# Rounds of four on two engines, eight row buffers, no rounding for small items and bounded scatter-adds in a routed expert stage

**Profiler page.** One profiled execution on the slowest core, in us unless ns is written; L12 is line 12 of the kernel. 1 busy time (PEld: TensorE's weight loads), 2 busy tenths in 40 slices (PEclk: granted clock), 3 DMA queues, 4 the chain that ended last, 5 costly groups with the idle time before them and its releaser, 6 DMA issues. The chain is left out here.

```text
span 1344.0 us, 33401 instructions
## 1 busy us (share of the span) xinstructions
PE 1217.0 (91%) x10066; PEld 892.0 (66%) x10067; DVE 734.4 (55%) x1594; ACT 591.7 (44%) x1176; POOL 397.1 (30%) x312
## 2 busy tenths in 40 slices
PE   7999999999999999999998998979899896989870
PEld 5888787887877878877863455646566564656540
DVE  5445756757566576665576563554445454545520
ACT  2453333433434344243421464665456654556530
POOL 0001030020300202002033255555455545546530
PEclk9999999999999999999999998999899998999995
DMA  7631210102102020010113788998799989889943
GB/s 235 256 122 34 66 35 27 58 18 66 35 9 76 18 66 23 14 58 27 49 64 105 245 283 253 297 299 251 222 313 278 314 249 303 256 268 291 284 100 66
DMA packets 68773, 202.65 MB, mean 151 GB/s; under 512 B 16127, under 2 KB 23295, under 8 KB 58512
## 3 DMA queue, kind: packets, MB, share of 16 engines
q1 hardware_dynamic: 44736, 160.30, 33.3%
q0 software_dynamic: 23888, 40.60, 15.0%
HBM read 177.85 MB, written 33.23 MB: 157 GB/s over the span
## 5 line engine op out<-in xcount | busy, mean ns | idle before, releaser
L462 POOL TENSOR_TENSOR rstd<-vep,half 128x1 f32<-128x1 f32 x32 | 20.8, 649 | 543.8 <-DVE vep L639 543.8
L992 PE MATMUL bank<-ch,wkh 128*128 128x256 f32 x512 | 158.0, 309 | 4.5 <-DVE prob L764 2.6
L564 ACT ACTIVATE kt<-bank,colb 128x256 f32<-128x256 f32 x128 | 60.7, 474 | 222.2 <-PE bank L994 222.2
L1407 POOL DMA_INDIRECT xg<-xn_rows,ig x95 | 120.7, 1270 | 102.3 <-issue 56.3
L1569 DVE TENSOR_TENSOR gul<-wgu,guh 128x2048 fp32r<-128x2048 f32 x54 | 123.9, 2294 | 42.3 <-ACT guh L1484 42.3
L994 PE MATMUL bank<-ch,wkl 128*128 128x256 f32 x512 | 145.5, 284 | 0.0
L993 PE MATMUL bank<-cl,wkh 128*128 128x256 f32 x512 | 145.5, 284 | 0.0
L1715 PE MATMUL ebank<-guh,xth 128*128 128x512 f32 x264 | 112.6, 426 | 4.9 <-issue 3.9
L1008 PE MATMUL bank<-wvh,ch 128*128 128x512 f32 x256 | 108.6, 424 | 0.0
L1717 PE MATMUL ebank<-guh,xtl 128*128 128x512 f32 x264 | 107.7, 408 | 0.0
L992 PEld LDWEIGHTS bank<-ch,wkh 128*128 128x128 f32 x512 | 98.4, 192 | 13.9 <-issue 11.9
(11 more groups left out here) (275 smaller groups left out, 2575.7 us busy)
## 6 DMA issues: line engine op xcount, KB each, us to landing
wgu<-in_egu SPq DMA_DIRECT2D x54, 1024.0 KB, 8.5
wd<-in_edn SPq DMA_DIRECT2D x54, 512.0 KB, 6.4
sgu<-in_egu SPq DMA_DIRECT2D x17, 1024.0 KB, 8.9
craw<-in_ctx SPq DMA_DIRECT2D x32, 514.0 KB, 3.3
sdn<-in_edn SPq DMA_DIRECT2D x17, 512.0 KB
wqkv<-in_wqkv SPq DMA_DIRECT2D x1, 3072.0 KB, 18.4
second_sums<-x1b SPq DMA_DIRECT2D x9, 256.0 KB, 4.4
xa<-in_x SPq DMA_DIRECT2D x8, 256.0 KB, 2.8
```

The costliest lines, as they stand in the source:

```text
L992: mm(out, wkh[:, c, w], h[:, c, :], start=c == 0, stop=False)
L1407: nc.gpsimd.indirect_dma_start(tile.xg[item.xq][:, :], None, d.xn, bass.IndirectOffsetOnAxis(ig[item.q][:, tile.half:tile.half + 1], 0), b ...
```

**Timings so far.**

- median of 3 runs: 1354.09 us (1352.13 to 1357.38)
- the profiled execution: 1345.71 us, span 1344.0 us
- TensorE matmul busy: 1217.0 us, 91%
- VectorE / ACT / GpSimd busy: 734.4 / 591.7 / 397.1 us
- mean granted TensorE clock: 0.967
- weight loads in the expert stage: 71 of 1024 KB and 71 of 512 KB

**Task.**

```python
scores = sigmoid(x @ gate_w.T)                  # 64 experts
topw, topi = top_k(scores, 8)
topw = topw / topw.sum(-1, keepdims=True)
# each expert e, for the tokens that chose it (at most 512):
g = silu(x_e @ expert_wg[e].T)                  # 512 -> 256
u = x_e @ expert_wu[e].T
y_e = (g * u) @ expert_wd[e].T                  # 256 -> 512
out = shared(x) + sum over the 8 experts of topw * y
```

**Change tried.** Row buffers per half go from four to eight and gathers from four to six items ahead. VectorE and ACT take rounds of four items, as TensorE did; where a round's place in a ring of eight is needed, ACT and TensorE branch between two buffers, and VectorE computes the address. For items whose first tile is small, ACT and VectorE copy one element where they rounded and subtracted the whole weight matrix. Each scatter-add gets a bound, so that slots whose row number lies beyond the tokens are left out.

```diff
-NX, NW, NY = 4, 4, 8
-AHEAD = 4
+NX, NW, NY = 8, 4, 8
+AHEAD = 6
...
                     nc.gpsimd.indirect_dma_start(sums[item.par], rows, tile.ys[item.q][:, :], None,
-                                                 compute_op=ALU.add).then_inc(s_added[item.par], 16)
+                                                 bounds_check=T - 1, oob_is_err=False, compute_op=ALU.add).then_inc(s_added[item.par], 16)
...
+                def into(ys):
+                    nc.scalar.activation(ys[:, :], y_ps[tile.half][:, :], ACT.Copy,
+                                         scale=tg[:, :, :, :, :].rearrange("p v r e w -> p (v r e) w")[:, bass.ds(item.col(tile.half), 1), 1]).then_inc(tile.s["y_ready"], 1)
...
+                with act.If(((item.i + U) & (U - 1)) < UPE):
+                    into(tile.ys[item.k % UPE])
+                with act.Else():
+                    into(tile.ys[item.k % UPE + UPE])
...
-                its = items(act, it, part - 1, 7, TAB2)
+                its = items(act, it, part - 1, 7, TAB2, UPE)
...
-                        high_gu(its[k + 2].w, its[k + 2].par, its[k + 2].wturn)
+                        act.wait_ge(s_wgu[its[k + 2].w], (its[k + 2].wturn + 1) * 16)
+                        act.sem_inc(tick, 1)
+                        with act.If(its[k + 2].valid < TABLE + 1):
+                            high_gu(its[k + 2].w, its[k + 2].par, its[k + 2].wturn)
+                        with act.Else():
+                            nc.scalar.copy(guh[its[k + 2].par][0:1, 0, 0:1], wgu[its[k + 2].w][0:1, 0, 0:1]).then_inc(s_w["gu_high"], 1)
...
-            rounds(act, n, part_of)
+            rounds(act, n, part_of, UPE)
...
-                its = items(dve, it, part - 1, 7, TAB2)
-                its.update(items(dve, it, part + 6, AHEAD - 2, TAB2))
+                its = items(dve, it, part - 1, 7, TAB2, UPE)
+                its.update(items(dve, it, part + AHEAD, 4, TAB2, UPE))
...
-                        low_gu(its[k + 2].i, its[k + 2].w, its[k + 2].par)
-
-            rounds(dve, n, part_of)
+                        dve.wait_ge(s_w["gu_high"], its[k + 2].i + (BIAS + 1))
+                        dve.sem_inc(tick, 1)
+                        with dve.If(its[k + 2].valid < TABLE + 1):
+                            low_gu(its[k + 2].i, its[k + 2].w, its[k + 2].par)
+                        with dve.Else():
+                            V.tensor_copy(gul[its[k + 2].par][0:1, 0, 0:1], wgu[its[k + 2].w][0:1, 0, 0:1]).then_inc(s_w["gu_low"], 1)
+
+            rounds(dve, n, part_of, UPE)
...
+                    q = item.k % UPE
+                    with pe.If((item.i & (NX - 1)) < UPE):
+                        turn_rows(item, tile, q)
+                    with pe.Else():
+                        turn_rows(item, tile, q + UPE)
```

More of the change, by code:

```diff
@@ L1239, in stage_b @@
         guh = [sb(f"guh{i}", [P, DC, 2 * I], F32R) for i in range(2)]
-        igs = sb("ig", [P, U, 2], I32)
-        ig, ia = [igs[:, i, :] for i in range(U)], [sb(f"ia{i}", [P, 2], I32) for i in range(U)]
+        igs, ias = sb("ig", [P, U, 2], I32), sb("ia", [P, U, 2], I32)
+        ig, ia = [igs[:, i, :] for i in range(U)], [ias[:, i, :] for i in range(U)]
         last_slot = d.picked[:, 0:2, :].rearrange("p f e -> p (f e)").rearrange("p (e w) -> p e w", w=2)
@@ L1287, in __init__ @@
                 self.k, self.par, self.q, self.w = k, k % 2, k % U, k % NW
-                self.xq, self.turn, self.wturn = k % NX, (u // NX) * it + k // NX, (u // NW) * it + k // NW
+                self.wturn = (u // NW) * it + k // NW
+                self.turn = None if k < 0 else self.i // NX if type(it) is int else self.i >> 3
                 self.valid, self.two, cb, self.more = values
@@ L1405, in gather @@
             def gather(item, tile):
-                nc.gpsimd.indirect_dma_start(tile.xg[item.xq][:, :], None, d.xn,
+                nc.gpsimd.indirect_dma_start(tile.xg[item.q][:, :], None, d.xn,
                                              bass.IndirectOffsetOnAxis(ig[item.q][:, tile.half:tile.half + 1], 0),
-                                             bounds_check=T - 1, oob_is_err=False).then_inc(tile.s_g[item.xq], 16)
+                                             bounds_check=T - 1, oob_is_err=False).then_inc(tile.s_g[item.q], 16)
             def scatter(item, tile):
@@ L1423, in scatter @@
                     nc.gpsimd.indirect_dma_start(sums[item.par], rows, tile.ys[item.q][:, :], None,
-                                                 compute_op=ALU.add).then_inc(s_added[item.par], 16)
+                                                 bounds_check=T - 1, oob_is_err=False, compute_op=ALU.add).then_inc(s_added[item.par], 16)
                 with pool.Else():
                     nc.gpsimd.indirect_dma_start(half_rows[item.par], rows, tile.ys[item.q][:, 0:D // 2], None,
-                                                 compute_op=ALU.add).then_inc(s_added[item.par], 16)
+                                                 bounds_check=2 * T - 1, oob_is_err=False, compute_op=ALU.add).then_inc(s_added[item.par], 16)
             for j in range(EARLY, K):
@@ L1490, in weigh @@
                 act.sem_inc(tick, 1)
-                nc.scalar.activation(tile.ys[item.q][:, :], y_ps[tile.half][:, :], ACT.Copy,
-                                     scale=tg[:, :, :, :, :].rearrange("p v r e w -> p (v r e) w")[:, bass.ds(item.col(tile.half), 1), 1]).then_inc(tile.s["y_ready"], 1)
+                with act.If(((item.i + U) & (U - 1)) < UPE):
+                    into(tile.ys[item.k % UPE])
+                with act.Else():
+                    into(tile.ys[item.k % UPE + UPE])
             def shared_xt(j):
@@ L1579, in low_x, with slot @@
                     V.tensor_copy(tile.xtf[item.par][:, :, :], turned[:, :, 0:HALF]).then_inc(tile.s["xT_low"], 1)
+            def slot(table, item, first, n):
+                at = nc.s_assert_within(((item.i + U) & (U - 1)) * 2 + first, 0, 2 * U - 1, skip_runtime_bounds_check_because="masked")
+                return table[:, :, :].rearrange("p q h -> p (q h)")[:, bass.ds(at, n)]
             def gather_rows(item):
                 first = nc.s_assert_within((item.more & (TABLE - 1)) - E, 0, (NR - 1) * E - 1, skip_runtime_bounds_check_because="only used where the item is valid")
-                V.tensor_copy(ig[item.q][:, :], src[:, :, :].rearrange("p r e -> p (r e)")[:, bass.ds(first, 2, E)]).then_inc(s_ig, 1)
+                V.tensor_copy(slot(igs, item, 0, 2), src[:, :, :].rearrange("p r e -> p (r e)")[:, bass.ds(first, 2, E)]).then_inc(s_ig, 1)
             def scatter_rows(item):
@@ L1590, in scatter_rows @@
                 for half in range(2):
-                    ins = V.tensor_copy(ia[item.q][:, half:half + 1], dst[:, :, :, :].rearrange("p v r e -> p (v r e)")[:, bass.ds(item.col(half), 1)])
+                    ins = V.tensor_copy(slot(ias, item, half, 1), dst[:, :, :, :].rearrange("p v r e -> p (v r e)")[:, bass.ds(item.col(half), 1)])
                 ins.then_inc(s_ia, 1)
@@ L1717, in split_mm, with turn_rows @@
                 return mm(out, al[:, c, :], bh[:, c, :], start=False, stop=c == n - 1)
+            def turn_rows(item, tile, q):
+                pe.wait_ge(tile.s_g[q], ((item.turn if tile.half == 0 else item.cbq) + 1) * 16)
+                for c in range(DC):
+                    last = tr(xt_ps[tile.half][:, c * P:(c + 1) * P], tile.xg[q][:, c * P:(c + 1) * P], ident)
+                last.then_inc(tile.s["xT"], 1)
             def turn_x(item, tile):
-                pe.wait_ge(tile.s_g[item.xq], ((item.turn if tile.half == 0 else item.cbq) + 1) * 16)
                 done(pe, tile, "xT_low", item, 1)
-                for c in range(DC):
-                    last = tr(xt_ps[tile.half][:, c * P:(c + 1) * P], tile.xg[item.xq][:, c * P:(c + 1) * P], ident)
-                last.then_inc(tile.s["xT"], 1)
+                if type(item.i) is int:
+                    turn_rows(item, tile, item.q)
+                else:
+                    q = item.k % UPE
[3 more added lines that the diff above has]
+                        turn_rows(item, tile, q + UPE)
             def turn_h(item, tile):
```

**Forecast.** TensorE does most of the expert stage's work and waits mainly for VectorE's h. Gains of 24 (h), 6 (gathered rows), 2 (small items) and 2 (skipped slots) less 6 (costs) give 28 us: 1326 us, range 1303 to 1350.

**Effect.** Faster: a run takes 3.1% less time than it did.

The changed kernel takes 1312.34 us (median of 4 runs, 1309.59 to 1314.24) against 1353.67 us before: ratio 0.9689, 95% interval 0.9662 to 0.9716. The profiled execution of before took 1345.71 us, some 8 us under the median of its kernel, and that of after 1314.24 us; so the two traces, with spans of 1344.0 and 1312.5 us, differ by 31.5 us and not by 41.

What follows compares the result with a forecast made beforehand.

Steps and rivals of the forecast that it cites:

- the price of jumping over a long body: VectorE's 6.35 us gap at its loop's turn: jumping back over the unrolled eight; with fours, some 1 to 2 us.
- that of loading table entries: VectorE's 1.00 us gap in the middle of the unrolled eight, read as the price of loading table entries.
- TensorE's waits for h: Expert stage: with VectorE in rounds of four, 24 of TensorE's 29.6 us of waiting for VectorE's h go.
- The opposing case: VectorE's jump costs 6.35 us whatever the body, TensorE's 29.6 us double: about 1379 us; chance of slower by over 0.5%: 0.14.
- Gathered rows: TensorE's 9.3 us of waiting for gathered rows: eight buffers and six items ahead take 6 us of it.
- Costs of branches: New branches on TensorE, ACT and VectorE, larger preparation and TensorE's own turns: together perhaps 6 us back.
- a gain of 2 us: Scatter-adds: skipped empty slots relieve the DMA queues, 2 us gained.

**Why the prediction was right in its direction, and where its sum was wrong.**

The main cause of the gain is VectorE's loop of four items in place of eight. With that alone, all else as before, the kernel took 1294.28 us, ratio 0.9584, where the whole change measured 1312.34 us, ratio 0.9689; with VectorE alone put back to eight in the changed kernel it took 1358.84 us, ratio 1.0067. The shorter loop gained in two ways: VectorE no longer waits for code at each turn, and its empty rounds behind the last item no longer hold up the end.

**Why the turn was dear.** The forecast read the 6.35 us gap where VectorE's loop of eight turned back as the price of jumping over a long body, and the 1.00 us gap in the middle as that of loading table entries. The jump was the larger part of it, but not the whole. At that turn the chain of work of before has these pieces (start, us; DVEq is VectorE's sequencer, and L1302 loads table entries):

```profile
940.32 5.31 issue
...
945.93 1.87 DVEq L1302
...
947.92 0.59 DVEq L1302
```

The wait of 5.31 us stands right behind the loop's branch. VectorE was still finishing a subtraction in 2.1 us of it, so 3.2 us of it fall into the gap; the two loads of table entries take 2.5 us of the gap. With rounds of four alone the gaps at the start of a round were 1.1 to 2.1 us, and an instruction queue of the DMA engines (q14) moved 2 packets from 800 to 1250 us where it had moved 38. With 256 instructions that never run added to the body of four in the changed kernel, it took 1549.43 us, TensorE waited 205.4 us for h instead of 4.0, one round of VectorE stood still for 5.65, 5.58 and 3.16 us around its far jumps, and the queue moved 93 packets where the changed kernel had 42. So the waits at the jumps are for code. The Trainium skill, page "Runtime: NRT & Kernel Launch", section "Instruction fetch mechanics", says that a taken branch whose target lies outside the pages that the engine holds must wait for a DMA fetch. The trace agrees, with those 38 and 2 packets; the page gives refills of 16 KiB, and this queue's packets of before were 8 KB (0.69 MB in 84), so for their size the measurement decides.

The other steps:

- **TensorE's waits for h, 24 of 29.6 us forecast to go.** 25.6 us went (29.6 to 4.0). The opposing case, that the jump costs the same whatever the body and is paid twice as often (1379 us), fell with the gaps of 1.1 to 2.1 us. In the whole change the gaps at the start of a round were still 2.0 to 5.1 us. They are mostly loads of table entries, which stand bare where the dropped subtraction no longer covers them; TensorE hardly felt them.
- **Gathered rows, 6 us.** The waits fell from 9.3 to 0.9 us, about as forecast. With VectorE's fours but four buffers TensorE waited 16.0 us for gathered rows. The last scatter-add began at 1273.51 us with the fours alone and at 1261.87 us with everything, in one trace of each, so all other parts gave the stage some 12 us. How these divide among buffers, roundings and skipped rows was not tried part by part.
- **Costs of branches, 6 us.** On TensorE they were not seen: its waits at its own turns were 11.8 us before and 11.3 us after.
- **The step that failed: what stands behind the stage was left out of the sum, and the bounds on the scatter-adds entered it as a gain of 2 us.** An engine's loop has a fixed count, so after the last item it still jumps through its empty rounds. Before, VectorE did so until 1343.5 us, long after the merge had landed at about 1325 us; with its four empty rounds left out the kernel of before lost 20 us (1347.5 to 1327.41). The rounds of four won that too: with them alone VectorE's loop ended at 1273.0 us, before the merge. The bounds (which leave out slots without a token) then gave more than that back. The 32 scatter-adds in GpSimd's unrolled body (8 items, 2 halves, 2 kinds) got a register instruction each, and its empty rounds went from 3 us to some 33 us, ahead of the merge that ends the kernel. Without the bounds the changed kernel took 1285.86 us, ratio 0.9518, and with the bounds but without GpSimd's empty rounds 1281.59 us, ratio 0.9522, against 1312.34 us, ratio 0.9689. So by the ratios the bounds cost some 23 us net in this kernel.

That the forecast of 28 us came near the measured 41 us is in part luck, as two terms that it lacked had opposite signs: 20 us won at the end by VectorE's short rounds, about 30 us lost there by GpSimd's long ones, beside a stage that ended 43 us sooner in the traces where 28 had been counted. With GpSimd's empty rounds left out, the same change gained 66 us (1347.5 to 1281.59). A part of what the stage gained beyond the waits goes with the clock: from 770 to 1262 us the mean granted TensorE clock was 0.96 before and 0.99 after, and the three products of the gate and up step took 428, 408 and 409 ns a piece before and 419, 401 and 400 ns after. Over the 264 of each that is (9 + 7 + 9) ns x 264 = 7 us, an estimate, as ends of matmuls are modelled.

**What to carry to other kernels.**

A long unrolled loop can make an engine wait microseconds for code at its far jumps: 5.31 us at one turn of VectorE's loop of eight here, against gaps of 1.1 to 2.1 us, loads of table entries included, with the loop of four alone. A small addition per item, here one register instruction for each scatter-add, can bring such waits to a loop that had none. Look for gaps of 2 to 6 us with no releaser behind a branch, and for packets on the instruction queue beside them; shorten the body before looking for data that is late. Tell them apart from loads of table entries, which the rows of the engine's sequencer show (1.85 and 1.10 us at one turn here). Look also behind the last item: a loop with a fixed count runs through its empty rounds, and the engine that is slowest in them, or that still has a job to do after them, sets the end.

**What was not expected of the hardware.**

A small growth of a loop body was dear: 32 register instructions more in GpSimd's body of eight items took its empty rounds from 3 us (1305.16 to 1308.1 us) to 33 us (1263.8 to 1296.6 us), with 18 packets on the instruction queue in that stretch after. Inside the stage the same waits on GpSimd cost nothing that shows (ratios 0.9522 with them and 0.9518 without). Skipping a block of code that is never run can cost as much as the turn of the loop itself, 5.58 against 5.65 us. At what length this begins, and whether the place of the code counts beside its length, was not measured.
